# Moving the small TensorE products and the GpSimd splits to other slots in a software-pipelined attention and FFN block

## The diff under test

No instruction is added or removed. On TensorE the transposes of xn and of the shifts, the projections, the four parts of the down product and the square sums go to later slots, all of them even; before, many lay in odd slots. ScalarE's and VectorE's partners move with them, VectorE's two writes of o_sb go to slots 93 and 94 (from 94 and 96), and GpSimd's six splits go from offsets -66 to -59 to offsets -62 to -46. SyncE's stores of the parts follow them.

```diff
--- before.py
+++ after.py
@@ -277,10 +277,10 @@
                         rest_of_setup()
                 if due(n, -74) is not None:
                     xn_store(due(n, -74))
-                if due(n, -61) is not None:
-                    parts_out(due(n, -61), 0, Q_PART)
-                if due(n, -58) is not None:
-                    parts_out(due(n, -58), 1, K_PART)
+                if due(n, -55) is not None:
+                    parts_out(due(n, -55), 0, Q_PART)
+                if due(n, -45) is not None:
+                    parts_out(due(n, -45), 1, K_PART)
                 if due(n, -32) is not None:
                     rows_in(due(n, -32))
                 if due(n, -6) is not None:
@@ -291,8 +291,8 @@
                     xn_back(due(n, 8))
                 if due(n, 28) is not None:
                     x_back(due(n, 28))
-                if due(n, 97) is not None:
-                    o_out(due(n, 97))
+                if due(n, 95) is not None:
+                    o_out(due(n, 95))
 
             for n in range(FIRST, LAST):
                 slot(n)
@@ -467,25 +467,25 @@
                     elif half == 1:
                         sum_step(b, w, 0)
                         sum_step(b, w, 1)
-                if due(n, -73) is not None:
-                    xn_transpose(due(n, -73))
-                if due(n, -69) is not None:
-                    q_project(due(n, -69))
-                if due(n, -67) is not None:
-                    k_project(due(n, -67))
-                if due(n, -65) is not None:
-                    v_project(due(n, -65))
-                if due(n, -7) is not None:
-                    shift_transpose(due(n, -7), 0)
-                if due(n, 9) is not None:
-                    shift_transpose(due(n, 9), 1)
+                if due(n, -72) is not None:
+                    xn_transpose(due(n, -72))
+                if due(n, -68) is not None:
+                    q_project(due(n, -68))
+                if due(n, -66) is not None:
+                    k_project(due(n, -66))
+                if due(n, -64) is not None:
+                    v_project(due(n, -64))
+                if due(n, -6) is not None:
+                    shift_transpose(due(n, -6), 0)
+                if due(n, 10) is not None:
+                    shift_transpose(due(n, 10), 1)
                 if due(n, 70) is not None:
                     xr_transpose(due(n, 70))
-                for t, at in enumerate((75, 77, 78, 80)):
+                for t, at in enumerate((76, 78, 80, 82)):
                     if due(n, at) is not None:
                         down(due(n, at), t)
-                if due(n, 82) is not None:
-                    square_sums(due(n, 82))
+                if due(n, 86) is not None:
+                    square_sums(due(n, 86))
                 if score_at(n):
                     score_unit(*score_at(n))
                 if due(n, U0) is not None:
@@ -607,20 +607,20 @@
                 for half, at in enumerate((-76, -75)):
                     if due(n, at) is not None:
                         norm_x(due(n, at), half)
-                for which, at in enumerate((-69, -67)):
+                for which, at in enumerate((-68, -66)):
                     if due(n, at) is not None:
                         whole(due(n, at), which)
-                for which, at in enumerate((-68, -66)):
+                for which, at in enumerate((-67, -65)):
                     if due(n, at) is not None:
                         high(due(n, at), which)
                 if due(n, -67) == 0:
                     setup_bv()
                 if due(n, -14) is not None:
                     copy_values(due(n, -14))
-                if due(n, -7) is not None:
-                    shift_copy(due(n, -7), 0)
-                if due(n, 9) is not None:
-                    shift_copy(due(n, 9), 1)
+                if due(n, -6) is not None:
+                    shift_copy(due(n, -6), 0)
+                if due(n, 10) is not None:
+                    shift_copy(due(n, 10), 1)
                 for half, at in enumerate((44, 45)):
                     if due(n, at) is not None:
                         norm_a(due(n, at), half)
@@ -635,8 +635,8 @@
                 for f, at in ((0, 74), (2, 75)):
                     if due(n, at) is not None:
                         square(due(n, at), f)
-                if due(n, 80) is not None:
-                    t_copy(due(n, 80))
+                if due(n, 82) is not None:
+                    t_copy(due(n, 82))
                 if n == SETUP:
                     setup_ff()
 
@@ -783,11 +783,11 @@
                 if due(n, -81) is not None:
                     wait(dve, sm["rs1"], due(n, -81))
                     aggregate("1", due(n, -81))
-                if due(n, -73) is not None:
-                    xnT_clamped(due(n, -73))
-                    is_valid(due(n, -73))
-                if due(n, -65) is not None:
-                    v_add(due(n, -65))
+                if due(n, -72) is not None:
+                    xnT_clamped(due(n, -72))
+                    is_valid(due(n, -72))
+                if due(n, -64) is not None:
+                    v_add(due(n, -64))
                 if due(n, -9) is not None:
                     split_shift(due(n, -9), 0)
                 if due(n, 7) is not None:
@@ -822,15 +822,15 @@
                         statistics("c", y[due(n, at) % 2], half)
                 if due(n, 61) is not None:
                     aggregate("c", due(n, 61))
-                if due(n, 82) is not None:
-                    square_sums(due(n, 82))
+                if due(n, 86) is not None:
+                    square_sums(due(n, 86))
                 for half, at in enumerate((86, 89)):
                     if due(n, at) is not None:
                         wait(dve, sm["t_copied"], due(n, at) + 1)
                         statistics("d", t_sb, half)
                 if due(n, 90) is not None:
                     aggregate("d", due(n, 90))
-                for half, at in enumerate((94, 96)):
+                for half, at in enumerate((93, 94)):
                     if due(n, at) is not None:
                         final(due(n, at), half)
                 if n == SETUP:
@@ -1016,20 +1016,20 @@
                     rsqrt_of("1", due(n, -80))
                 if due(n, -79) is not None:
                     bias_of("1", due(n, -79))
-                if due(n, -66) is not None:
-                    split_mid(due(n, -66), 0)
-                if due(n, -64) is not None:
-                    split_left(due(n, -64), 0)
                 if due(n, -62) is not None:
-                    split_low(due(n, -62), 0)
+                    split_mid(due(n, -62), 0)
                 if due(n, -61) is not None:
-                    split_mid(due(n, -61), 1)
-                if due(n, -60) is not None:
-                    split_left(due(n, -60), 1)
-                if due(n, -59) is not None:
-                    split_low(due(n, -59), 1)
-                if due(n, -23) is not None:
-                    place_values(due(n, -23))
+                    split_left(due(n, -61), 0)
+                if due(n, -56) is not None:
+                    split_low(due(n, -56), 0)
+                if due(n, -55) is not None:
+                    split_mid(due(n, -55), 1)
+                if due(n, -53) is not None:
+                    split_left(due(n, -53), 1)
+                if due(n, -46) is not None:
+                    split_low(due(n, -46), 1)
+                if due(n, -24) is not None:
+                    place_values(due(n, -24))
                 if due(n, 24) is not None:
                     residual(due(n, 24), 0)
                 if due(n, 38) is not None:
@@ -1058,10 +1058,10 @@
                     c_invert(due(n, 65))
                 if due(n, 66) is not None:
                     c_bias(due(n, 66))
-                if due(n, 83) is not None:
-                    d_root(due(n, 83))
-                if due(n, 84) is not None:
-                    d_square(due(n, 84))
+                if due(n, 87) is not None:
+                    d_root(due(n, 87))
+                if due(n, 88) is not None:
+                    d_square(due(n, 88))
                 if due(n, 91) is not None:
                     d_scale(due(n, 91))
                 for f, at in ((1, 76), (3, 77)):
```

## What the kernel has to compute

```python
# attention part, 16 heads of 8 features, e = layernorm(x)
q = e @ Wq.T + bq; k = e @ Wk.T + bk; v = e @ Wv.T + bv        # split into heads
p = softmax(where(isnan(qk), -inf, q @ k.T) / sqrt(s))         # over the keys
p = p * triu(ones((s, s)))                                     # mask AFTER the softmax
z = (p @ v).reshape(b, s, d)
a = layernorm(e + z) * gamma + beta
x = x + layernorm(a)
# FFN part, f = layernorm(x); ternary_linear normalises its rows by their root mean square
h = gelu(ternary_linear(f, w_up))                              # 128 -> 512
x = x + layernorm(ternary_linear(h, w_down))                   # 512 -> 128
```

## Where the time went without the edit

| what | value |
|---|---|
| time, median of 3 runs | 1064.66 us (1059.75 to 1067.75) |
| profiled execution: its own time / span | 1064.95 us / 1063.2 us |
| PE busy | 903.9 us (85%) |
| DVE busy | 832.7 us (78%) |
| ACT busy | 760.1 us (71%) |
| POOL busy | 650.9 us (61%) |
| granted TensorE clock, mean | 0.972 |
| chain that ended last | PE 45%, DVE 25%, issue 10%, ACT 9%, POOL 5%, DMA 4% |

### One profiled run, no edit

One profiled execution on the slowest core, in us unless ns is written; L12 is line 12 of the kernel. 1 busy time (PEld: TensorE's weight loads), 2 busy tenths in 40 slices (PEclk: granted clock), 3 DMA queues, 4 the chain that ended last, 5 costly groups with the idle time before them and its releaser, 6 DMA issues.

```text
span 1063.2 us, 24458 instructions
## 1 busy us (share of the span) xinstructions
PE 903.9 (85%) x9197; PEld 353.6 (33%) x9197; DVE 832.7 (78%) x1489; ACT 760.1 (71%) x1043; POOL 650.9 (61%) x1217
## 2 busy tenths in 40 slices
PE   3358988898999999898999989898999998999844
PEld 1112332343434333343434333343434333333322
DVE  2488998789797979889797979889797979795320
ACT  2205777787777777787777887787777787878732
POOL 5424364767675756667676666767675766465752
PEclk9998999999999989899999999999999999999966
DMA  4436161606152341605143251606152250400000
GB/s 103 93 89 131 33 130 34 129 23 116 37 101 73 64 110 32 140 23 104 50 86 88 52 122 32 141 22 120 34 101 73 52 111 19 76 13 23 21 4 16
DMA packets 100646, 74.92 MB, mean 70 GB/s; under 512 B 8488, under 2 KB 100392, under 8 KB 100520
## 3 DMA queue, kind: packets, MB, share of 16 engines
q1 hardware_dynamic: 100528, 73.36, 32.4%
HBM read 39.19 MB, written 34.08 MB: 69 GB/s over the span
## 4 chain that ended last, share of the span: by engine, by line
PE 45%; DVE 25%; issue 10%; ACT 9%; POOL 5%; DMA 4%; SPq 2%; POOLq 0%; ACTq 0%; DVEq 0%
DVE neg_max L690 16%; PE sums L381 9%; PE ring L341 7%; PE ring L355 6%; PE ring L365 6%; PE misc L442 6%; ACT probs L599 5%; PE sums L392 3%; DVE o_sb L772 3%; DMA k_rows<-part_dram 3%; PE sums L386 3%; ACT a_out L521 1%; PE misc L420 1%; PE misc L415 1%; DVE z L755 1%
## 5 line engine op out<-in xcount | busy, mean ns | idle before, releaser
L690 DVE TENSOR_REDUCE neg_max<-ring 128x2 f32<-128x1024 f32 x512 | 613.4, 1212 | 118.3 <-PE ring L355 116.7
L599 ACT ACTIVATE probs<-ring 128x1024 f32<-128x1024 f32 x512 | 520.5, 1023 | 182.5 <-PE ring L341 177.9
L885 POOL TENSOR_SCALAR_AFFINE_SELECT diag<-probs 128x256 f32<-128x256 f32 x512 | 211.3, 413 | 298.5 <-ACT probs L599 293.3
L355 PE MATMUL ring<-k_rows,q_rows 48*128 48x512 bf16 x1024 | 203.4, 395 | 45.8 <-ACT probs L599 28.8
L341 PE MATMUL ring<-q_rows,k_rows 50*128 50x512 bf16 x1024 | 202.2, 392 | 41.9 <-DVE neg_max L690 38.7
L381 PE MATMUL sums<-probs,v_one 128*32 128x512 f32 (+3 forms) x2048 | 194.4, 452 | 1.0 <-ACT probs L599 0.7
L341 PEld LDWEIGHTS ring<-q_rows,k_rows 50*128 50x128 bf16 x1024 | 49.3, 93 | 229.2 <-DVE neg_max L690 119.3
L392 PE MATMUL sums<-probs,v_one 128*32 128x128 f32 (+2 forms) x1536 | 121.1, 387 | 0.0
L386 PE MATMUL sums<-diag,v_only 128*32 128x128 f32 x2048 | 107.7, 283 | 1.5 <-POOL diag L885 1.4
L355 PEld LDWEIGHTS ring<-k_rows,q_rows 48*128 48x128 bf16 x1024 | 50.3, 95 | 111.5 <-ACT probs L599 65.0
L386 PEld LDWEIGHTS sums<-diag,v_only 128*32 128x32 f32 x2048 | 49.4, 109 | 83.7 <-issue 54.5
(11 more groups left out here) (116 smaller groups left out, 1011.2 us busy)
## 6 DMA issues: line engine op xcount, KB each, us to landing
part_dram<-parts SPq DMA_DIRECT2D x192, 128.0 KB, 2.4
q_rows<-part_dram SPq DMA_DIRECT2D x32, 384.0 KB, 6.5
k_rows<-part_dram SPq DMA_DIRECT2D x32, 384.0 KB, 10.1
x_in<-in_L_attn_embedded_dram SPq DMA_DIRECT2D x16, 256.0 KB, 3.1
xn_dram<-xn SPq DMA_DIRECT2D x16, 256.0 KB, 2.4
xn_res<-xn_dram SPq DMA_DIRECT2D x16, 256.0 KB, 3.1
x_res<-in_L_attn_embedded_dram SPq DMA_DIRECT2D x16, 256.0 KB, 2.9
out_dram<-o_sb SPq DMA_DIRECT2D x16, 256.0 KB, 8.7
```

What stands on the lines that cost most here:

```text
L355: last = nc.tensor.matmul(ring_of("max", b, u)[:, hp, :], q_rows[b % 2][r:r + ROWS, pair, qt * P:(qt + 1) * P], k_rows[b % 2][r:r + ROWS, ...
L599: nc.scalar.activation(probs[s % RING][:, :, :], ring_of("score", b, s)[:, :, :], ACT.Exp, scale=INV_SQRT_S).then_inc(sm["exp_done"], 1)
L690: nc.vector.tensor_reduce(neg_max[:, 2 * (u // T):2 * (u // T) + 2, u % T], ring_of("max", b, u)[:, :, :], AX_X, ALU.max, negate=True).the ...
L885: nc.gpsimd.affine_select(out=diag[s % RING][:, :, :], in_=probs[s % RING][:, :, kt * P:(kt + 1) * P], compare_op=ALU.is_ge, fill=0.0, bas ...
```

## Expected

No single engine binds the whole batch: TensorE after the first FFN product's fills, VectorE from 600 to 620.7 us. Sum: 1064.7 - 30 (2 us times 15 batches) + 4 (start) = 1038.7 us; predicted 1038, range 1020 to 1060.

## On the chip

Run time went down by 1.2%.

| | before | after |
|---|---|---|
| time, median | 1062.72 us (1059.75 to 1067.75, 4 runs) | 1050.97 us (1048.29 to 1053.14, 4 runs) |
| ratio, with its 95% interval | | 0.9883 (0.9835 to 0.9932) |
| profiled execution: span | 1063.2 us | 1051.4 us |
| VectorE busy | 832.7 us | 802.2 us |

The change makes the kernel 1.2% faster: 11.8 us, where 26 were forecast. First the page of the kernel after: busy times, then the chain of work that ended last.

What follows compares the result with a forecast made beforehand.

Steps and rivals of the forecast that it cites:

- 2.6 us of VectorE's time per batch are taken away: Slots 26 to 6: splits kept away from o_sb and z take 2 x 0.8 + 1.0 us per batch from VectorE.
- The gain is near 2.5 us per batch, capped by TensorE: Same stretch, 600 to 620.7 us, filled by VectorE: TensorE's 18.02 us of work there caps the gain near 2.5 us.
- Spreading the down product and the square sums moves 1 us of TensorE's work to where it has room: Slots 12 to 22: about 1 us of TensorE's work leaves its own stretch for one with a little room.
- the 2 us per batch of the sum: Steady state: net gain counted per batch, times 15 batches, 30 us less.
- q's product shares a slot with the widest sums: TensorE's heavy slots: could starve VectorE and ScalarE 0.5 us per batch beyond the gain, 1076 us; slower by over 1%: 0.08.
- The start costs about 4 us: Batch 0: second low split behind batch 1's bias on GpSimd; row loads at 47.4 us, before 43.8; about 4 us once.

## Afterwards

### Why the prediction was right in direction and too large in size

**The main cause.** The kernel got faster because GpSimd's splits of q and k no longer run while VectorE writes o_sb and z. With the splits (and their stores, and the placing of the values) moved alone the kernel took 1042.65 us against 1062.7, a ratio of 0.9812: more is gained than by the whole change, which took 1050.97. With o_sb then put back onto the splits in their new slots it took 1050.04 us. In the first of these no o_sb operation took over 0.51 us; in the second 11 of 64 took 1.25 us again, because each started inside a split and ended just behind it. The wait that this shortens is TensorE's for the row maxima, which stand behind o_sb and z on VectorE: between 260 and 900 us it was 28.9 us before, 1.3 with the whole change, 6.5 with the splits alone and 22.6 with o_sb put back.

**"2.6 us of VectorE's time per batch are taken away": right.** Before, two o_sb operations per batch took 1.25 us and not 0.38, and in most batches a z operation 1.44 and not 0.42: 2 x 0.87 + 1.0 = 2.7 us. In the two batches of the steady state where z was quick (0.50 and 0.44 us), its predecessor, the clamp of the denominators, was caught in the same way: 1.13 and 1.19 us where the median is 0.20.

**"The gain is near 2.5 us per batch, capped by TensorE": the mechanism right, the size too large.** With the splits alone the period (the time of one batch in the steady state) fell from 59.30 to 57.73 us, by 1.57 us. The stretch from slot 26 to 6, in which o_sb and the second z lie, gave 1.93 us: TensorE no longer waits for a row maximum there (2.27 us per batch before) and is busy for 20.34 of 21.19 us, so little is left to win. And 0.36 us went again in slots 7 to 16, where TensorE now waited for the rows of q and k, whose last loads took 9.7 us from issue to landing, hardly less than the 10.1 before, while the batch had become shorter (5.9 us of such waits between 260 and 900 us, in 10 places; 1.5 in the whole change).

**"Spreading the down product and the square sums moves 1 us of TensorE's work to where it has room": this step failed.** It supports the 2 us per batch of the sum, of which 1.02 came. The work did move: TensorE is busy for 1.0 us less in slots 7 to 16 and for 1.07 us more in slots 17 to 25, which took the last part of the down product. But the first stretch became only 0.73 us shorter and the second 1.12 us longer. The forecast looked for room on TensorE and VectorE and not on ScalarE. The last part of the down product went to slot 18, and the copy of its result with it, onto the slot in which ScalarE also copies the values. The exponential behind the two came later, and TensorE waited 1.20 us for it in each batch. With the copy of the values three slots earlier that wait was 0.59 us and the kernel took 1040.85 us, 10.1 us less. So of the 20.1 us that the splits bring, the rest of the change gave back 8.3, and taking this one stack away wins all of that back. The other 0.51 of the 1.12 us stays when the stack is gone: about half of the moved 1.07 us found room. Without the stack the period is 57.67 us against 57.73 with the splits alone, but that is a balance and not an absence of effects: slots 7 to 16 are 1.09 us shorter, slots 17 to 25 and slots 26 to 6 longer by 0.51 and 0.52.

**"q's product shares a slot with the widest sums", the feared loss: it did not show in the time.** With products, partners and o_sb moved and the splits left, the kernel took 1053.15 us against 1062.7, faster and not slower. Part of that is the main cause again: the moved writes of o_sb meet fewer splits. It may not be added to the other gain. A loss may hide in the 0.52 us just named for slots 26 to 6, where this product lies; no run shows it alone.

**"The start costs about 4 us": about right, in part by luck.** The sum put the loads of the first rows at 47.4 us in place of 43.8; they were issued at 45.8. It took from the old trace that the statistics of batch 1 end on GpSimd at 41.2 us, and they ended at 39.0: before, a VectorE operation of 128 x 2 elements took 7.50 us beside GpSimd's memsets, after 2.20; the memsets now come 3.6 us earlier. The first row maximum starts at 59.2 us and not at 56.7, the first exponential at 89.4 and not at 85.5. With the old order of splits for batch 0 alone the first exponential came at 87.0 us, so some 1.5 of the 3.9 us are not the splits', which alone the sum had named. The time of that kernel, 1049.31 us, is too near 1050.97 to settle what was saved in the end.

**Not in the prediction: the order on SyncE.** The store of the output went ahead of the loads of the rows, and the loads had to wait for the last o_sb. In batch 14 that held TensorE up for 2.0 us, and behind this wait its granted clock was 0.5 for 3.4 us. With the store put back behind the loads, the kernel took 1047.72 us; its runs just touch those of the whole change.

**Not in the prediction: the clock.** In the old trace two batches of the steady state took 61.4 and 61.3 us where the others took 59.3. They are the two in which the granted clock fell to 0.5 (1.2 of 2.4 GHz) for 6.8 us, each time just behind a wait of 1.42 us for a row maximum, which itself had waited for a caught o_sb. TensorE's wait and then the window behind it (PE busy, PEld, DVE, ACT, POOL, PEclk, DMA share, GB/s):

```profile
371.25 0.39 PE L341 MATMUL ring<-q_rows,k_rows 50*128 50x512 bf16 x2 [1.42 <-DVE neg_max L690]
```

```profile
371.80:378.60 6.80, 6.53 (x38) 1.30 (x36) 6.39 (x8) 4.53 (x8) 6.24 (x10) 0.50 0.98 156
```

The same wait stood in nine other batches without a fall, so what decides it stays open. The change removes these waits, and with them about 4 us in this one trace; over its runs the mean granted clock was 0.978 to 0.981, over those of the old kernel 0.969 to 0.980, the slowest runs having the lowest. The clock is not the main cause: the periods of 59.30 and 58.28 us are those of batches at full clock, and the old kernel's runs at 0.980 took 1058.1 to 1062.4 us against 1050.2 for the run of the change at 0.980.

The sum of the profiled executions, in us after minus before: first exponential +3.9, the two batches from there -1.6, batches 2 to 12 -14.5, from batch 13 to the last exponential +1.7, the end -1.3; together -11.8. Of the 14.5, 11 x 1.02 = 11.2 are the shorter period; most of the rest are the two batches in which the clock fell.

### What to carry to other kernels

When two engines get in each other's way, read shortest, median and longest of each kind of instruction: a longest of three times the median, at a place where the other engine runs a long operation, names the pair, and moving the one that is not bound is cheap. Before small pieces of work move to other slots, write down for each slot what all engines have there, also those that the change only drags along; one collision on ScalarE (0.6 us per batch) undid nearly half of the gain here. Two moves that remove the same overlap are not to be added. And before a long batch is put down to a slow instruction, look at the granted clock of that batch.

### What the runs showed of the hardware

A VectorE operation with two tensor operands in SBUF that starts together with one of GpSimd's splits, or inside it, ends only just behind it. A z operation starts at 618.10 us in the old trace, together with a split of 1.16 us, and takes 1.44 us; VectorE and then GpSimd there:

```profile
618.10 1.44 DVE L755 TENSOR_TENSOR z<-sums_t,inv_den 128x256 f32<-128x256 f32 x1
```

```profile
618.10 1.16 POOL L901 TENSOR_TENSOR parts<-qk,parts 128x512 bf16<-128x512 f32 x1
```

The clamp, at 375.45 us, ended 0.07 us behind a split of 1.16 us that had begun at 375.35. With o_sb put onto the new splits, one that began at 544.17 us, 0.15 us inside a split, ended 0.15 us behind it. So the small instruction pays for the rest of the long one, however little it reads itself (128 x 32 elements, 1.13 us). The other way round less shows: a split that began 0.10 us behind a quick o_sb operation took 1.26 us where 1.15 or 1.16 is usual. What the splits and these VectorE operations have in common is two tensor operands in SBUF. The row maximum, which reads PSUM, took 1.21 us on average before and after, beside splits or not, and the reciprocal of the denominators, with one operand, 352 to 355 ns in all 32 places of the old trace.

The Trainium skill, in "SBUF — State Buffer", section "Who interferes with whom", states this as a rule: a VectorE instruction with two inputs in SBUF contends with a GpSimd instruction that reads SBUF, the one that is issued second blocks until the first is done, and a reduction never contends. The traces agree on the first, and on the second for VectorE's operation behind a split; which of the two was issued first can't be read where both start within 0.02 us, as with z. On the third they are no test, since the reductions beside the splits read PSUM.

At the start of the kernel a VectorE operation with one operand was caught as well, by memsets, which only write: it began at 23.96 us, GpSimd's four memsets ran from 23.98 to 31.44, and it ended at 31.46.

```profile
23.96 7.50 DVE L659 TENSOR_SCALAR ff_abs<-ff_abs 128x2 f32<-128x2 f32 x1
```

That a stack of two copies on ScalarE (0.70 us for the values, 0.59 for t_sb) costs 0.61 us in the period, nearly all of the 0.70 us that the values take, although ScalarE is busy for only 72% of the span, was not expected either. The likely reason, which no run shows by itself, is in the program: TensorE can run only as far ahead as the ring of three PSUM tiles lets it.
